# Two steps unrolled ahead of the loop, ReLU by image pairs, keys ahead of queries, a norm written reversed

### What does this kernel compute?

```python
def step(h, p):                         # block 2, scanned over NB = 33 sets of weights
    op = argmax(h[0, 0, :19])           # one token picks the operation of all
    q, k, v = h @ p['wq'][op], h @ p['wk'][op], h @ p['wv'][op]
    attn = softmax(q k^T * scale)
    h = where(p['am'][op], (attn v) @ p['wo'][op], h)
    z = relu(h @ p['w1'][op] + p['b1'][op]) @ p['w2'][op] + p['b2'][op]
    return where(p['fm'][op], z, h)     # where both masks are false the step changes nothing

x = x + adder_convs(ln_c(x))            # block 1: |x - w| convolutions, 1x1 and 3x3
t = t + scan(step, ln_t(t))             # block 2
x = x + quantised_convs(ln_c(x))        # block 3: two 3x3
t = t + stu(ln_t(t))                    # block 4: causal convolution with 16 filters, mixed by one of 4 sets
```

### What does the change do?

The loops over steps become nested branches for two steps, each with its own copy of the step's code, and then two nested loops (4 and 8 turns) that hold a third copy; a code of zero leaves at the first branch that sees it. In attention keys are projected ahead of queries, the ReLU and the matmuls of the key differences go by pairs of images, and the idle matmuls are changed (values 3 to 1, two new ones ahead of the projections, four wide ones in place of seven narrow ones after the 1x1 adder). Norm 3 writes URV reversed at once, TensorE starts on its first half, and the plain copy UPZ is made afterwards. The first of the two last additions no longer waits for the last mix.

```diff
+def active_steps(e, code, step):
+    def taken():
+        return e.snap(code, min_val=0, max_val=4 * NB + 7)
+    with e.If(taken() > 0):
+        step(taken())
+        with e.If(taken() > 0):
+            step(taken())
+            with e.If(taken() > 0):
+                with e.Fori(0, STEPS[0]):            # STEPS = (4, 8), was (3, 4, 3)
+                    with e.If(taken() > 0):
+                        with e.Fori(0, STEPS[1]):
+                            c = taken()
+                            with e.If(c > 0):
+                                step(c)
+                            e.nop()
+                    e.nop()
...
 # ScalarE, attention
-                        a.activation(RISE[0:QT, j % 2, :, :], PS[0:QT, 4:8, 0:HT], ACT.Relu)
+                        for p in range(2):
+                            a.wait_ge(s["sc_rise"], k * 14 + (2 * j + p + 1))
+                            if j > 1:
+                                a.wait_ge(s["top_step"], k * 28 + (4 * j + 2 * p - 6))
+                            a.activation(RISE[0:QT, j % 2, 2 * p:2 * p + 2, :], PS[0:QT, 4 + 2 * p:6 + 2 * p, 0:HT], ACT.Relu)
...
 # TensorE, attention
+                    keep_warm(WARM["projections"])
                     t.wait_ge(s["att_w"], k * 16 + 16)
...
-                    for h in range(2):
-                        for i in range(2):
+                    for i in (1, 0):
+                        for h in range(2):
...
-                            if b == 1 and j < NQ - 1:
-                                rises(j + 1)
+                            if b % 2 and j < NQ - 1:
+                                rises(j + 1, b // 2)
...
 # norm 3: ScalarE
-            for h in range(2):
-                a.wait_ge(s["ln_out"], 6 + h + 1)
-                a.activation(URV[:, 1024 - lo - HT:1024 - lo], UPZ[:, 2 + lo + HT - 1:2 + lo - 1:-1], ACT.Copy)
             a.wait_ge(s["ut_done"], 1)
             a.activation(UT[:, 0:4, :], ...)
+            a.activation(UPZ[:, 2:2 + T], URV[:, 1023:1023 - T:-1], ACT.Copy).then_inc(s["u_plain"], 1)
 # VectorE
-            norm(3, X1, lambda h: UPZ[:, 2 + h * HT:2 + (h + 1) * HT], None, summed)
+            norm(3, X1, lambda h: URV[:, 1023 - h * HT:1023 - (h + 1) * HT:-1], None, summed)
...
-            v.wait_ge(s["mix_done"], 16)
             for a2 in range(2):
+                v.wait_ge(s["mix_done"], 14 + 2 * a2)
                 v.tensor_tensor(y[:, :, a2], x3[:, :, a2], bank(6 + a2), ALU.add)
 # TensorE
-            t.wait_ge(s["urv_ready"], 2)
-            for c in range(2):
-                for i in range(4):
-                    ...
-            t.wait_ge(s["ut_ready"], 2)
+            t.wait_ge(s["ln_out"], 7)
+            for c in range(2):
+                turned(c, 0)
+            t.wait_ge(s["ln_out"], 8)
+            for c in range(2):
+                for i in range(1, 4):
+                    last = turned(c, i)
+            t.wait_ge(s["ut_act"], 1)                # ut_dve only ahead of the fifth group
```

More of the change, by code:

```diff
@@ L8 @@
-from contextlib import ExitStack, contextmanager
+from contextlib import ExitStack
 import concourse.bass as bass
@@ L31 @@
 NB, NOPS, HID = 33, 19, 128
-STEPS = (3, 4, 3)
-WARM = dict(inputs=6, means=4, squares=2, deviations=4, choice=8, weights=8, exponentials=2, sums=2, copies=11, evictions=3, relus=4, values=3)
-SHORT = 7
+STEPS = (4, 8)
+WARM = dict(inputs=6, means=4, squares=2, deviations=4, choice=8, weights=8, exponentials=2, sums=2, copies=11, evictions=3, shifts=4, relus=4, values=1, projections=2)
 OPW = 1024
@@ L71 @@
 DVE_UPTO = [g - a for g, a in enumerate(ACT_UPTO)]
[L74 to L89, removed]
+def active_steps(e, code, step):
+    def taken():
+        return e.snap(code, min_val=0, max_val=4 * NB + 7)
+    assert 2 + STEPS[0] * STEPS[1] >= NB
+    with e.If(taken() > 0):
[11 more added lines that the diff above has]
+                    e.nop()
 def build(nc, x, par, con, ws1, wa1c, wa1r, ws2, wa2c, wa2r, amt, fmt, fwa, fwb, aw,
@@ L212, in build @@
             "wmx_part wmx_rows wmx_row wmx_bc q_sc q_chain cq_chain cq_done x2_ready q_xin cc_done cv_relu cv_q x3_ready x3_sum "
-            "wexp w_fill w_soft u_mixed w_chain sg_ready d_chain d_ready lags_in ut_done ut_ready urv_ready u_done uev_act uev_dve mix_done y_ready stored"
+            "wexp w_fill w_soft u_mixed w_chain sg_ready d_chain d_ready lags_in ut_done ut_act ut_dve u_plain u_done uev_act uev_dve mix_done y_ready stored"
         ).split()}
@@ L270, in _, with step @@
             sp.reg_mov(chosen, 1)
-            with active_steps(sp, code):
+            def step(c):
                 n = sp.snap(chosen, min_val=1, max_val=NB)
@@ L276, in _ @@
                 fetch()
-            sp.wait_ge(s["ln_out"], 8)
+            active_steps(sp, code, step)
+            sp.wait_ge(s["u_plain"], 1)
             for b in range(NIMG):
@@ L412, in _, with step @@
             a.reg_mov(chosen, 1)
-            with active_steps(a, code) as c:
+            def step(c):
                 with a.If((c & 1) > 0):
@@ L417, in _ @@
                     for h in range(2):
-                        a.wait_ge(s["att_proj"], k * 4 + (2 * h + 1))
+                        a.wait_ge(s["att_proj"], k * 4 + (h + 3))
                         a.activation(half(QT_, h), bank(h), ACT.Copy).then_inc(s["q_done"], 1)
@@ L421, in _ @@
                     for j in range(NQ):
[L422 to L425, removed]
+                        for p in range(2):
+                            a.wait_ge(s["sc_rise"], k * 14 + (2 * j + p + 1))
+                            if j > 1:
+                                a.wait_ge(s["top_step"], k * 28 + (4 * j + 2 * p - 6))
+                            a.activation(RISE[0:QT, j % 2, 2 * p:2 * p + 2, :], PS[0:QT, 4 + 2 * p:6 + 2 * p, 0:HT],
+                                         ACT.Relu).then_inc(s["rise_out"], 1)
                     a.wait_ge(s["v_proj"], k + 1)
@@ L470, in _ @@
                 a.reg_mov(code, a.snap(code) & (OPW - 1))
+            active_steps(a, code, step)
             a.activation(WSM[:, 44:45], con_("eps6", 1), ACT.Sqrt)
@@ L480, in _ @@
             norm(3, "eps5")
+            a.wait_ge(s["ut_done"], 1)
+            a.activation(UT[:, 0:4, :], PS[:, 4, 0:512].rearrange("p (i m) -> p i m", i=4), ACT.Copy).then_inc(s["ut_act"], 1)
             a.wait_ge(s["zeroed"], 5)
-            for h in range(2):
-                a.wait_ge(s["ln_out"], 6 + h + 1)
[L484 to L489, removed]
+            a.wait_ge(s["ln_out"], 8)
+            a.activation(UPZ[:, 2:2 + T], URV[:, 1023:1023 - T:-1], ACT.Copy).then_inc(s["u_plain"], 1)
             for u in range(0, 64, 2):
@@ L796, in _, with step @@
             v.reg_mov(na, 0); v.reg_mov(nf, 0)
-            with active_steps(v, code) as c:
+            def step(c):
                 past()
@@ L801, in _ @@
                     k = v.snap(na, min_val=0, max_val=NB)
-                    v.wait_ge(s["att_proj"], k * 4 + 2)
+                    v.wait_ge(s["att_proj"], k * 4 + 1)
                     v.tensor_copy(half(KEYS, 0), bank(2)).then_inc(s["keys_done"], 1)
                     v.drain()
-                    v.wait_ge(s["att_proj"], k * 4 + 4)
+                    v.wait_ge(s["att_proj"], k * 4 + 2)
                     v.tensor_tensor(APART, bank(3), half(KEYS, 0), ALU.subtract).then_inc(s["keys_done"], 1)
@@ L808, in _ @@
                     for j in range(NQ):
-                        v.wait_ge(s["rise_out"], k * 7 + (j + 1))
                         for b in range(NIMG):
+                            if b % 2 == 0:
+                                v.wait_ge(s["rise_out"], k * 14 + (2 * j + b // 2 + 1))
                             v.wait_ge(s["sc_done"], k * 28 + (4 * j + b + 1))
@@ L869, in _ @@
                 v.reg_mov(code, v.snap(code) & (OPW - 1))
+            active_steps(v, code, step)
             norm(2, X, lambda h: half(XN, h))
@@ L897, in _ @@
             v.wait_ge(s["zeroed"], 5)
-            norm(3, X1, lambda h: UPZ[:, 2 + h * HT:2 + (h + 1) * HT], None, summed)
+            norm(3, X1, lambda h: URV[:, 1023 - h * HT:1023 - (h + 1) * HT:-1], None, summed)
             v.wait_ge(s["ut_done"], 2)
-            v.tensor_copy(UT[:, 4:8, :], PS[:, 5, 0:512].rearrange("p (i m) -> p i m", i=4)).then_inc(s["ut_ready"], 1)
+            v.tensor_copy(UT[:, 4:8, :], PS[:, 5, 0:512].rearrange("p (i m) -> p i m", i=4)).then_inc(s["ut_dve"], 1)
             for u in range(1, 64, 2):
@@ L991, in _ @@
             mm(PS[0:1, 5, 500:501], CON[:, 0:1], CON[:, 0:1]).then_inc(s["adder_done"], 1)
-            for _ in range(SHORT):
-                mm(PS[0:1, 5, 500:501], CON[:, 0:1], CON[:, 0:1])
+            keep_warm(WARM["shifts"], b=5)
             t.wait_ge(s["ws_rep"], 10)
@@ L1039, in _, with step @@
             t.reg_mov(chosen, 1)
-            with active_steps(t, code) as c:
+            def step(c):
                 keep_warm(WARM["weights"])
@@ L1058, in against, with rises @@
```

(32 more changed lines are left out.)

### What does the profiler show before the change?

The page is one execution under the profiler, slowest core; times in us unless marked ns, Lnnn a source line. Parts: engine busy times, 40 slices in busy tenths (PEclk is TensorE's granted clock), DMA queues, the critical chain, the costliest instruction groups (busy, mean ns, idle before and its releaser), DMA issues.

```text
span 376.6 us, 11555 instructions
## 1 busy us (share of the span) xinstructions
PE 348.6 (93%) x5075; PEld 203.8 (54%) x5075; DVE 222.4 (59%) x329; ACT 176.4 (47%) x168; POOL 19.8 (5%) x40
## 2 busy tenths in 40 slices
PE   8898999999999998698899998578799999999995
PEld 7435557744333346473463344344566666676784
DVE  1878999999999986555747766155321212121112
ACT  3852997888898931434547766213211111111110
POOL 4490000000000011000000000000000000000000
PEclk9999999999999999998999999899999999999999
DMA  5617200000000009000000000000310000000001
GB/s 165 216 21 263 83 3 0 2 2 3 2 2 2 2 5 337 18 16 2 0 2 2 2 2 0 0 2 0 87 44 4 3 3 3 3 2 3 5 3 44
DMA packets 10185, 12.80 MB, mean 34 GB/s; under 512 B 4102, under 2 KB 8984, under 8 KB 10136
## 3 DMA queue, kind: packets, MB, share of 16 engines
q1 hardware_dynamic: 9160, 8.85, 7.7%
q0 software_dynamic: 832, 3.00, 2.4%
q10 hardware_dynamic: 144, 0.20, 0.2%
HBM read 10.44 MB, written 0.40 MB: 29 GB/s over the span
## 4 chain that ended last, share of the span: by engine, by line
PE 79%; DVE 6%; issue 4%; ACT 4%; DMA 2%; SPq 1%; DVEq 0%; ACTq 0%
PE PS L917 79%; ACT pool_ L425 2%; DVE RSC L534 1%; DMA W1R<-in_fwa 1%; DMA W4R<-in_aw 1%; DVE pool_ L861 1%; DVE TMP L723 1%; DVE pool_ L751 0%; DVE pool_ L575 0%; ACT pool_ L445 0%; ACT SDC L340 0%; ACT H1P L371 0%; DVE X L766 0%; DVE TMP L764 0%; SPq L252 0%
## 5 line engine op out<-in xcount | busy, mean ns | idle before, releaser
L917 PE MATMUL PS<-pool_,CON 128*32 128x392 f32 (+2 forms) x1320 | 110.2, 492 | 0.6 <-DVE pool_ L751 0.4
L398 ACT ACTIVATE pool_<-TMP,WA 128x3136 f32<-128x3136 f32 x27 | 78.1, 2925 | 12.2 <-PE PS L917 11.4
L917 PEld LDWEIGHTS PS<-pool_,CON 128*32 128x32 f32 (+1 forms) x1320 | 49.5, 110 | 59.2 <-issue 46.4
L751 DVE TENSOR_SCALAR pool_<-TMP,WA 128x3136 f32<-128x3136 f32 x45 | 81.3, 1848 | 0.1
L905 DVE COPY pool_<-PS 128x392 f32<-128x392 f32 x32 | 18.1, 567 | 83.3 <-PE PS L917 83.3
L494 ACT ACTIVATE pool_<-PS 128x392 f32<-128x392 f32 x32 | 15.9, 498 | 85.0 <-PE PS L917 85.0
L917 PE MATMUL PS<-HE,WS 128*32 128x136 f32 (+3 forms) x1024 | 46.3, 333 | 0.8 <-DVE WS L900 0.8
L917 PE MATMUL PS<-pool_,WS 128*32 128x392 f32 (+3 forms) x1024 | 46.3, 333 | 0.0
L917 PEld LDWEIGHTS PS<-HE,WS 128*32 128x32 f32 x1024 | 31.4, 111 | 16.3 <-issue 10.0
L917 PEld LDWEIGHTS PS<-pool_,WS 128*32 128x32 f32 x1024 | 32.0, 110 | 14.8 <-issue 8.6
L917 PE MATMUL PS<-CON 128*128 128x196 f32 (+2 forms) x208 | 37.0, 322 | 1.2 <-DVE QZ L567 0.5
(11 more groups left out here) (222 smaller groups left out, 295.4 us busy)
## 6 DMA issues: line engine op xcount, KB each, us to landing
pool_<-in_pho SPq DMA_DIRECT2D x1, 3144.0 KB, 12.0
HE<-in_phe SPq DMA_DIRECT2D x1, 3136.0 KB, 11.7
QZ<-CW SPq DMA_DIRECT2D x12, 98.0 KB, 2.2
CW<-in_cw POOLq DMA_DIRECT2D x2, 576.0 KB, 4.7
CON<-in_con POOLq DMA_DIRECT2D x1, 732.5 KB, 5.8
out_y<-Y SPq DMA_DIRECT2D x1, 392.0 KB, 2.4
CQ<-in_ws SPq DMA_DIRECT2D x16, 9.0 KB
MPP<-in_mpp POOLq DMA_DIRECT2D x1, 256.0 KB, 3.0
```

The source lines that it names most:

```text
L398: a.activation(RING[:, g % RG, :, :].rearrange("p b (r c) -> p b r c", r=SIDE), window(n // CQ), ACT.Abs, bias=WA2[:, n:n + 1], scale=-1.0 ...
L751: v.tensor_scalar(RING[:, g % RG, :, :].rearrange("p b (r c) -> p b r c", r=SIDE), window(n // CQ), WA2[:, n:n + 1], None, ALU.max).then_i ...
L917: return t.matmul(out_, lhsT, rhs, start=start, stop=stop, skip_group_check=True)
```

### How fast was the old version?

| | |
|---|---|
| profiled execution, its own time | 378.57 us |
| its span, granted TensorE clock over it | 376.6 us, 0.991 |
| TensorE matmul busy | 348.6 us (93%) |
| VectorE, ScalarE busy | 222.4 us (59%), 176.4 us (47%) |
| block 2 with its decisions | about 148.5 to 236.2 us of the span |
| 7 ReLUs of attention, L425, each | 1477 ns |
| 28 maxima of attention, L813, each; idle before them | 563 ns; 6.2 us |
| granted clock in 173 to 176 us and 241 to 244 us | 0.50, 0.53 |
| the two additions that end block 4, L911, together | 1.04 us |
| convolution of block 4, TensorE without a gap | 270.4 to 372.7 us |

### What was predicted before the run?

TensorE is busy 93% of the span, but the change acts in serial places where TensorE waits for other engines. Attention 4.4, end of block 2 3.8, norm 3 1.7 and last addition 0.5 sum to 10.4 us: 370.8 us, between 367.5 and 375.0.

### What happened to the run time?

New time over old: 0.970, so faster.

The changed kernel takes 369.25 us (median of four runs, 367.96 to 370.56); the kernel before takes 380.76 us over four (380.25 to 381.39). The ratio is 0.970, 95% interval 0.966 to 0.974: 11.5 us less.

What follows compares the result with a forecast made beforehand.

Steps and rivals of the forecast that it cites:

- The maxima: Attention's maxima: image pairs open the four-image ring, VectorE sets the pace, rounds fall from 2.61 to about 2.1 us; 3.0 us.
- The way into the maxima: Attention, ahead of the maxima: first maximum 0.7 us earlier by half a ReLU, key differences ready before queries another 0.6.
- The idle matmuls ahead of the projections: Attention's start: the two new idle matmuls end after the weights land and cost 0.4 us.
- The end of block 2: Last decision to norm 2: one failed branch takes about 2.2 us, norm 2 starts 3 us earlier; with clock 3.8.
- way to slower: Three step copies with a far jump: TensorE fetches cold instructions at each entry, stalls over 12 us, about 383 us.
- The spell at half clock in the maxima: Attention, around the maxima: the spell at half clock should shrink, for 0.5 us.
- Norm 3 and the end: Norm 3 to convolution: copy wait goes, turning starts early, 1.7 us; one last addition leaves the end, 0.5 us.

### Why was the prediction right, and which of its steps missed?

The prediction gave 370.8 us, with gains that sum up to 10.4 us (taken from its 381.0 us they give 370.6); 369.25 us was measured, 11.5 less than before (ratio 0.970, 0.966 to 0.974).

**The cause.** Three separate gains, each in a serial place where TensorE waited for another engine or for its own code, and the 102 us of block 4's convolution stayed as they were. Run alone on the kernel before, attention by image pairs with keys first gave the ratio 0.985 (5.6 us less), norm 3 written reversed with the two relaxed waits 0.990, the straight copies of the step 0.994 (2.1 us less). Their product is 0.970, the same as the whole change, so they are enough to explain it. The three intervals together are about 4 us wide to either side, so a smaller help or hindrance between the parts wouldn't show. The largest is attention: its 28 maxima went from 18.57 to 13.87 us in the traces, and took 13.81 us when the rest of the change was left out.

**The maxima.** The prediction said that a round of 2.61 us with 0.49 us of waiting would become one of 2.1 us, 3.0 us over six rounds. The mechanism was right and the size too small: a round takes 1.94 us, since four maxima start 0.49 us apart although each is recorded with 0.56 us. The 0.67 us per round make 4.0 us. The wait that the trace put down to VectorE understated its slack, because it is counted from the recorded end of the maximum before, though the next one can start 0.07 us ahead of that end, and because one more start in such a round came 0.56 us after the one before it.

**The way into the maxima.** Predicted 0.7 us from a half ReLU and 0.6 us from keys ahead of queries; the two traces show 1.34 us together, and no run took the two apart.

**The idle matmuls ahead of the projections.** Predicted at 0.4 us of loss. The loss was 0.60 us, but mostly of another kind: with attention's change alone that stretch took 5.23 us against 5.07 before, with the straight steps alone 5.52. SyncE, with the straight copies, issues the load of the weights 2.2 us after the decision (163.93 after 161.70) and no longer 1.7 us (163.40 after 161.67).

**The end of block 2: the step that failed.** The prediction took 2.2 us, ScalarE's time from the first decision to its table load, for the time that TensorE would need to leave by one failed branch, and gave the end of block 2 a gain of 3.8 us with the clock. ScalarE was even quicker, 1.0 us. TensorE took 4.61 us, against 6.00 before, so its next matmuls still came late and at half clock (0.50 granted in 236 to 239 us), and the whole stretch to norm 2's result gained 1.4 us in the traces. With the third copy of the step and its loops taken out, which leaves a kernel that can run two steps that change something and no more, TensorE was there after 1.71 us, norm 2 took 5.54 us instead of 7.28, and the kernel 365.33 us instead of 369.25. So about 2.9 us of TensorE's 4.61 come from the third copy that lies in its way out. That they are a fetch of code is argued and not shown: three packets of instructions move in that stretch with the copy and none without, but the last of them has gone over 2 us before TensorE starts, and the trace doesn't say which engine they serve. In the kernel before no packet moved either, though TensorE took 6.00 us out of its loops. The Trainium skill, "Runtime: NRT & Kernel Launch", section "Instruction fetch mechanics", states that a taken branch to a target outside the window already fetched forces a DMA fetch before execution goes on. The traces agree as far as the packets go, three against none. The prediction had this very mechanism as its way to slower, priced at over 12 us; what the copy cost here is some 3 us, 4 with the clock.

**The spell at half clock in the maxima.** Predicted to shrink for 0.5 us. It left the maxima, for about 0.8 us (18.57 us with it, 17.75 in a kernel with the old attention and no spell there), but 3.4 us at half clock then lay under the first scores, and the stretch from the maxima to the second FFN grew from 38.17 to 39.43 us. This isn't the change's doing alone: two kernels with the old attention, the one with the straight steps alone and the one with norm 3 alone, also had such a spell there, and took 40.23 and 41.43 us for the stretch. Of all six profiled executions only that of before had none there, and it was a lucky one (378.57 us, against a median of 380.76). The prediction had no term for this. What decides where a spell falls is left open; no run took it apart.

**Norm 3 and the end.** Predicted 1.7 and 0.5 us, measured 1.80 and 0.47 in the traces. Alone on the kernel before, this part took off 4.0 us by the ratio (1.2 to 6.7), which is more than its two places hold.

**The idle matmuls after the 1x1 adder.** The prediction gave this part of the change no term, and no run had it alone. It cuts TensorE's wait there from 1.78 to 0.47 us. Before and after, the place ran at full clock in the profiled executions; the kernel with the straight steps alone, which kept the narrow ones, had 31 to 35 us at a granted clock of 0.57 there and reached its first decision 2.0 us later than the kernel before. Whether the wide ones keep such a spell away is not shown: three profiled executions with narrow ones, that of before among them, had none either.

**How near the sum came.** That it came within 1.6 us is in part luck. In the two profiled executions the spans differ by 7.8 us: the maxima and their spell gained 1.2 us more than said, the end of block 2 gained 2.4 us less, and 1.3 us went back in the scores, which the sum didn't have. The medians lie 3.7 us further apart than the spans, and the granted clock goes with that. Of the 13 runs of the kernel before beside the experiments, the three with a mean granted clock of 0.991 or more took 377.45 to 378.42 us, and those with 0.983 or less 380.73 us and more; three of the changed kernel's four runs had 0.991. At 0.991 on both sides the gain is about 8 to 9.5 us (378.42 and 378.57 us against 369.00 to 370.56). The rest, 2 to 3.6 us, is most likely time at half clock, of which the changed kernel's runs had less; whether the change brought that about is open.

### What carries over to other kernels?

Where ScalarE, TensorE and VectorE hand a tile of several images around in a ring, split the ScalarE step so that the next engine starts on the first part: its own total rose here (7 times 1477 ns to 14 times 822 ns) and the maxima took about 4 us less, 4.7 with the spell of half clock that left them. When code is copied to avoid a loop, ask where the common way out leads: a rare copy that the usual path must jump over cost 2.9 us on TensorE and 0.2 us on ScalarE, so one engine's exit time says little of another's. A single profile is one execution: before a sum is built on it, see how far its own time lies from the median.

### What did the runs show of the hardware?

- A third copy of the step on the way out cost TensorE about 2.9 us (4.61 against 1.71 us from decision to matmul), and ScalarE 0.2 us (1.00 against 0.78 us from decision to table load).
- The half clock in norm 2 of the kernel after (0.50 granted, the 1.2 GHz level) came after 2.75 us without a matmul. That under its first scores (0.55 and 0.60 granted over the two stretches from 188 to 192 us) came after TensorE had been recorded busy for 5.00 of 5.00 us and then 1.72 of 2.00 us, so the busy share of the rows alone didn't tell that the clock would fall.
- Four reductions of 392 columns start 0.49 us apart, though each is recorded with 0.56 us.
- Writing norm 3's result to descending addresses took VectorE as long as writing it in order: two halves in 1.23 us in the kernel before and in the one with norm 3 alone changed. ScalarE's reversed copy of all 784 columns took 0.85 us in one piece, where two halves had taken 1.13 us.
